# VectorE copies the last two turned chunks of the softmax weights in both cross attentions

## The edit

ScalarE copies banks 4 and 5 (eight chunks) of each tile's turned weights. Bank 6 (two chunks) is copied by VectorE, with a semaphore of its own, after the maxima of the next tile and before the take of the tile before.

```diff
                     for k in ks:
-                        if k % 4 == 0:
-                            pe.wait_ge(self.copied, len(parts) * b + k // 4 + 1)
+                        if k == 8:
+                            pe.wait_ge(self.rest_copied, b + 1)
+                        elif k % 4 == 0:
+                            pe.wait_ge(self.copied, 2 * b + k // 4 + 1)
                         m = pe.matmul(PS[:, 7, 0:D], pT[:, k, :], self.valued[:, k, :], start=k == 0, stop=k == KC - 1)
...
                 def copy_weights(self, act, do, b):
-                    for n, (ks, halves) in enumerate(parts):
+                    for n, (ks, halves) in enumerate(parts[:2]):
                         act.wait_ge(self.turned, len(parts) * b + n + 1)
                         do(act.activation(pT[:, ks[0]:ks[-1] + 1, :].rearrange("p k i -> p (k i)"), PS[:, 4 + n, 0:len(ks) * P], ACT.Copy), self.copied, lag=1)
+
+                def copy_rest(self, dve, do, b):
+                    ks = parts[2][0]
+                    dve.wait_ge(self.turned, len(parts) * (b + 1))
+                    do(dve.tensor_copy(pT[:, ks[0]:ks[-1] + 1, :].rearrange("p k i -> p (k i)"), PS[:, 6, 0:len(ks) * P]), self.rest_copied)
...
                         self.normalise(dve, do, b, 1)
                         if b + 1 < NB:
                             self.maxima(dve, do, b + 1, 1)
+                        self.copy_rest(dve, do, b)
                         if b:
                             self.take(dve, do, b - 1)
```

More of the change, by code:

```diff
@@ L1691, in __init__ @@
                     self.keys, self.scores_of, self.valued, self.biased, self.rq, self.plain, self.bank_free = keys, scores_of, valued, biased, rq, plain, bank_free
-                    self.scored, self.free, self.less_max, self.exped, self.weights, self.turned, self.copied, self.out, self.taken = (sem(name + n) for n in (
-                        "_scores", "_sc_free", "_max", "_exp", "_weights", "_p_turned", "_p_copied", "_out", "_taken"))
+                    self.scored, self.free, self.less_max, self.exped, self.weights, self.turned, self.copied, self.rest_copied, self.out, self.taken = (sem(name + n) for n in (
+                        "_scores", "_sc_free", "_max", "_exp", "_weights", "_p_turned", "_p_copied", "_p_rest_copied", "_out", "_taken"))
                 def near(self, b):
@@ L1951, in ffn_up_pe @@
                     pe.wait_ge(a0.exped, 2 * NB)
-                    pe.wait_ge(a0.copied, len(parts) * NB)
+                    pe.wait_ge(a0.copied, 2 * NB)
+                    pe.wait_ge(a0.rest_copied, NB)
                 if half:
@@ L2400, in spline_pe @@
                 pe.wait_ge(hc_c, 2)
-                pe.wait_ge(a1.copied, len(parts) * NB)
+                pe.wait_ge(a1.copied, 2 * NB)
                 for b in range(NB):
```

## What the kernel has to compute

```python
# layer 0: 16 heads of 16, relative position bias
scores = jnp.einsum('bhtd,bhsd->bhts', q, k) + bias
weights = jax.nn.softmax(scores, axis=-1)
attn = jnp.einsum('bhts,bhsd->bhtd', weights, v)
attn = jnp.transpose(attn, (0, 2, 1, 3)).reshape(B, T, D) @ wo
...
# layer 1: 16 heads of 64, a null key and value in front of the 77, l2-normed q and k
sim = jnp.einsum('bhid,bhjd->bhij', q, k) * SCALE
attn = jax.nn.softmax(sim.astype(jnp.float32), axis=-1).astype(sim.dtype)
out = jnp.einsum('bhij,bhjd->bhid', attn, v)
out = out.transpose(0, 2, 1, 3).reshape(b, -1, INNER) @ Wout
out = layer_norm(out, g_out)
```

## The kernel as it stood

| | |
|---|---|
| time, median of 2 runs | 492.33 us (481.02 and 503.65) |
| profiled execution, its own time | 481.33 us |
| its span on the slowest core | 479.5 us (cores 471.4 to 479.5) |
| PE busy | 404.7 us, 84% |
| DVE busy | 313.5 us, 65% |
| ACT busy | 216.4 us, 45% |
| weighing, L1721 | 80 matmuls 20.9 us and 80 matmuls 19.8 us |
| copies of the turned chunks, L1739 | ACT, 24 instructions, 11.2 us |
| first cross attention's tiles | about 222 to 258 us |
| second cross attention's tiles | about 398 to 434 us |

### One profiled run, no edit

How to read it: one execution, slowest core, us unless ns; L and a number is a source line. 1 busy time by engine, 2 the same in 40 slices (tenths; PEclk the granted TensorE clock), 3 DMA queues, 4 the chain that set the end, 5 groups by cost and what they waited for, 6 DMA issues and landing times.

```text
span 479.5 us, 6806 instructions; the slowest of 8 cores (471.4 to 479.5 us)
## 1 busy us (share of the span) xinstructions
PE 404.7 (84%) x2231; PEld 308.4 (64%) x2231; DVE 313.5 (65%) x855; ACT 216.4 (45%) x602; POOL 70.6 (15%) x88
## 2 busy tenths in 40 slices
PE   8997998979889998488997888899999886995940
PEld 3555547879776488455785377578888775883520
DVE  1797867848997794637678987474604326486766
ACT  1586247675633432352784753122223376871200
POOL 7960204511028200001011000000000000002000
PEclk9998999989999959779799999999999897998585
DMA  7730000000032167570000506000000000000001
GB/s 173 172 124 1 1 0 1 1 3 1 1 108 69 31 132 193 92 196 1 2 0 1 167 11 169 7 1 1 0 0 1 0 2 1 1 1 0 2 0 44
DMA packets 22852, 20.52 MB, mean 43 GB/s; under 512 B 10523, under 2 KB 21304, under 8 KB 22304
## 3 DMA queue, kind: packets, MB, share of 16 engines
q1 hardware_dynamic: 22656, 20.04, 16.0%
q0 software_dynamic: 160, 0.04, 0.3%
HBM read 19.51 MB, written 0.56 MB: 42 GB/s over the span
## 4 chain that ended last, share of the span: by engine, by line
PE 34%; DVE 14%; ACT 6%; issue 3%; ACTq 0%; DVEq 0%
PE PS L2193 6%; PE PS L2200 6%; PE PS L1721 5%; PE PS L1703 3%; PE PS L2281 2%; ACT sc L1731 2%; PE PS L2157 2%; PE PS L2658 2%; DVE sc L1767 1%; PE PS L2273 1%; PE PS L304 1%; PE PS L1712 1%; PE PS L1834 1%; PE PS L1996 1%; PE PS L2171 1%
## 5 line engine op out<-in xcount | busy, mean ns | idle before, releaser
L2193 PE MATMUL PS<-bias,bk 128*128 128x256 f32 x128 | 32.8, 381 | 1.5 <-ACT bias L310 1.5
L2200 PE MATMUL PS<-bv,xvw 128*128 128x256 f32 x128 | 32.5, 379 | 0.0
L2234 ACT ACTIVATE xvw<-PS 128x256 f32<-128x256 f32 x32 | 12.3, 384 | 40.8 <-PE PS L2193 40.7
L2550 POOL TENSOR_TENSOR resid<-xa,bet 128x512 f32<-128x512 f32 x2 | 2.5, 1267 | 176.3 <-DVE xa L262 176.3
L1731 ACT ACTIVATE sc<-PS,minus_max,rq 128x78 f32<-128x78 f32 x64 | 25.7, 433 | 5.4 <-DVE minus_max L1760 5.3
L2193 PEld LDWEIGHTS PS<-bias,bk 128*128 128x128 f32 x128 | 24.0, 190 | 5.1 <-ACT bias L310 2.0
L2200 PEld LDWEIGHTS PS<-bv,xvw 128*128 128x128 f32 x128 | 24.3, 190 | 3.4
L1721 PE MATMUL PS<-xvw,pT 128*128 128x256 f32 x80 | 20.9, 417 | 0.2 <-ACT pT L1739 0.2
L1721 PE MATMUL PS<-O,pT 128*128 128x256 f32 x80 | 19.8, 402 | 0.2 <-ACT pT L1739 0.2
L1170 DVE SCALAR_TENSOR_TENSOR branch<-ywq,midw,branch 128x512 f32<-128x512 f32 x24 | 18.6, 775 | 0.3
L1721 PEld LDWEIGHTS PS<-xvw,pT 128*128 128x128 f32 x80 | 16.2, 209 | 3.6 <-issue 1.2
(11 more groups left out here) (491 smaller groups left out, 1042.6 us busy)
## 6 DMA issues: line engine op xcount, KB each, us to landing
bk<-in_L_xattn_Wkv SPq DMA_DIRECT2D x1, 2048.0 KB
bv<-in_L_attn_k SPq DMA_DIRECT2D x1, 2048.0 KB, 12.5
bk<-in_L_attn_kT SPq DMA_DIRECT2D x1, 2048.0 KB, 8.7
bv<-in_L_attn_v SPq DMA_DIRECT2D x1, 2048.0 KB, 10.3
bias<-biasrow SPq DMA_DIRECT2D x16, 77.0 KB, 5.4
ywq<-in_L_ffn_w1T SPq DMA_DIRECT2D x1, 1024.0 KB, 6.0
ywo<-in_L_ffn_w2T SPq DMA_DIRECT2D x1, 1024.0 KB, 9.7
ywq<-in_L_xattn_Wq SPq DMA_DIRECT2D x1, 1024.0 KB, 10.0
```

The costliest lines, as they stand in the source:

```text
L2193: m = pe.matmul(PS[:, 4 + k % 2, 0:W], bk[:, c, n * P:(n + 1) * P], xsT[:, c, half * W:(half + 1) * W], start=c == 0, stop=c == ND - 1)
L2200: m = pe.matmul(PS[:, 6 * half + i, 0:D], gl[:, k % 3, i * P:(i + 1) * P], bv[:, n, :], start=n == 0, stop=n == BC - 1)
L2234: do(act.activation(gl[:, k % 3, :], PS[:, 4 + k % 2, 0:W], ACT.Gelu), b_g)
```

## Timing with the edit

The edit cost 0.85% of the run time.

The changed kernel takes 485.21 us (median of 11 runs, 484.66 to 487.17), the kernel before 481.58 us (median of 10): a ratio of 1.0085, 95% interval [1.0066, 1.0104], which on 481.58 us is 3.2 to 5.0 us more. Executions in which the cores of a die were granted a lower TensorE clock, and the 503.65 us quoted ahead, are left out of every ratio here, and of an experiment's profile of such an execution only the cores at a granted clock of at least 0.91 are read.

The account below looks back on a forecast made before the run. TensorE was taken as mostly the limit in middle tiles, VectorE near each attention's end; 2.0 us in the second attention and 1.4 plus some 0.6 in the first, about 4 on 481.0 to 481.3, gave 485.0 us, between 480.5 and 490.5.

Parts of the forecast that it names:

- the last tile of the second attention: Second attention, last tile: VectorE's copy and the take of tile 2 come before the weighing, about 0.42 + 0.42 us.
- its 4 us: Both attentions together: about 4 us more, on the 481.0 to 481.3 us of the faster executions.
- ScalarE's gain: ScalarE without its smallest copy: about 0.3 us less per tile, counting perhaps once or twice per attention.
- The take of tile 1: Second attention, tile 2: VectorE's take of tile 1 moves from 421.68 to about 423.1, 1.4 us later.
- 1.4 + 0.9 - 0.3 = 2.0: Second attention, us: 1.4 for the later take, 0.9 in the last tile, less 0.3 of ScalarE.
- The first attention: Same order there: the take waits for turnings and copy, 1.4 us; some 0.6 us in the last tile and one before.
- The way to the other side: Takes have slack and ScalarE's 0.3 us counts in all eight tiles: 2.4 us less, 478.8 us; no own chance.

## Review

### Why the prediction was nearly right in its sum and where it missed

The main cause: VectorE takes its work in program order, and the new copy, which waits for the end of the turnings (TensorE's transposes of the softmax weights), was put ahead of the take (VectorE's reading of the result bank) of the tile before, which was ready first. In tile 2 of the two attentions the take starts 1.83 and 1.82 us after the turnings start, where it started 0.27 us after them. TensorE needs that take to weigh the next tile (to multiply its values by the turned weights into the same bank), and VectorE's own normalisations queue behind it. With the order of the two steps swapped and all the work left in place, 4.11 of the 4.74 us that the two attentions had lost (from the start of tile 1's turnings to the first TensorE work behind them) came back, and the whole kernel went from 1.0085 [1.0066, 1.0104] to 1.0032 [1.0007, 1.0057] of the time before.

The Trainium skill says in "Trainium Architecture — The Big Picture" (section "Inside one NeuronCore") that each engine has its own instruction stream and that they synchronise only through semaphores. By that rule, a wait at the head of VectorE's stream holds all that stands behind it there; the trace agrees, with VectorE idle for the last 1.2 us before the copy of tile 2 in the second attention (420.96 to 422.16) while the take behind it had its input.

The points of the prediction:

- **The time, and the step that failed.** 485.0 us was forecast, 485.21 measured. The step of the sum that failed is the last tile of the second attention: 0.9 us was put for VectorE's copy and take ahead of its weighing, and 1.29 was measured, as told below. The forecast also failed in its direction: it counted its 4 us from executions at 481.0 to 481.3 us, beside a median of 492.33 given for the kernel before, and read against that median 485.0 is a gain. It put 0.92 on "within 2%" and 0.05 on slower, where its own sum said slower by 0.8%, and the measured interval lies wholly above 1. A sum that comes out on one side should be told as that direction. That the total came so near is in part luck: from tile 1 on the two attentions lost 4.74 us where 4.0 were summed, and the way from the first attention to tile 1 of the second, which the sum left at nothing, was 1.48 us shorter in the profiled execution after, where seven of the eight cores were granted the full clock in tile 0 and seven of the eight before were not.
- **ScalarE's gain was said to be 0.3 us a tile, counting once or twice per attention.** Right from tile 1 on: its copies went from 1.36 to 1.09 us, and leaving the third copy out altogether shortened these stages of the two attentions by 0.35 and 0.28 us.
- **The take of tile 1 was to move by 1.4 us, and the chain with it.** Right, and a little small: it moved by 1.55 us, and from tile 2's turnings to tile 3's there are 1.46 us more in the second attention and 1.52 in the first. What was left out is the hand-over: the copy starts 0.10 us after the turnings end, and the take 0.04 us after the copy.
- **In the last tile, 0.42 + 0.42 us were to come ahead of the weighing, "1.4 + 0.9 - 0.3 = 2.0" in the second attention.** This term was mis-sized, 0.9 for 1.29 us (1.71 to 3.00 from the start of the last tile's turnings to that of its weighing). The two instructions, copy and take, are 0.84 us of it as said. The rest is 0.20 us of three gaps (0.10 from the turnings to the copy, 0.04 to the take, 0.06 to the weighing), 0.17 us because the weighing had begun before the modelled end of the last turning (428.94 in the timeline, where the chain's 429.10 was taken for its start), and 0.09 us by which the last six turnings end later behind the start of the first four. So that attention paid 2.48 us up to the last weighing, and 2.58 to the next work. The last tile in the kernel before, timeline, slowest core:

```profile
427.24 0.60 PE L1712 MATMUL PS<-ident,sc 128*128 128x128 f32 x4
...
428.23 0.88 PE L1712 MATMUL PS<-ident,sc 128*128 128x128 f32 x6 [0.39 <-DVE sc L1767]
...
428.94 4.48 PE L1721 MATMUL PS<-O,pT 128*128 128x256 f32 x20
```

- **The first attention was to pay 1.4 us, and 0.6 us more in the last tile and a tile before.** Right: 1.52, and 0.29 in tile 1 and 0.36 from the last turnings to the next TensorE work, 2.16 us from the unrounded starts. The end of the turnings that it worked with, 246.75, is 246.76 by the rows. In tile 1 it is the weighing again that waits for the late take (timeline of the changed kernel, slowest core):

```profile
239.50 2.86 PE L1723 MATMUL PS<-xvw,pT 128*128 128x256 f32 x12 [0.30 <-DVE xb L1781]
```

- **The way to the other side, that the takes have slack and ScalarE's 0.3 us counts in all eight tiles.** Neither holds: the wait ahead of the takes, added alone to the kernel before, cost 3.02 us from tile 1 on, and the third copy left out saved only 0.63 of the 1.6 us that 0.27 in each of those six tiles would make.

Of the 4.74 us, the wait makes about 3.0 (that wait alone added to the kernel before). The other 1.7 us are the difference to that run: by the rows, the copy's 0.42 us in front of the take with the gap behind it, less the little that ScalarE gains.

### What to carry to other kernels

When work moves from one engine to another, look at what it waits for and at what already stands behind that place in the new engine's program: an instruction of 0.42 us cost each attention 1.5 us between its last two tiles, because it brought a wait with it into a queue with ready work. Put the step that has its input ahead of the step that must wait, above all if another engine needs the former. And before paying anything to free an engine, read in which tiles that engine is waited for: here ScalarE was worth 0.6 us from tile 1 on, of the 1.6 us that six copies of 0.27 us seem to promise.

### What the runs showed that was not expected

The stages are far steadier than the times: over eight cores, the way from tile 2's turnings to tile 3's was 5.83 us on every core before and 7.28 to 7.29 us after in the second attention. Two executions of the kernel with the take first agreed to 0.01 us in every median of a stage over the cores read, while the whole kernel's ratio needed an interval 0.5% wide. A small change is better sized from such stages of all cores than from the kernel's time, if what lies outside them is read as well.

Tile 0 and, on one core, the last weighing are the exception, and there the granted clock differs. In tile 0 of the second attention twelve weighing multiplications took 4.23 us on a core of the kernel before where the clock was 0.68 of full speed from 404 to 412 us, and 2.75 us on another that was granted all of it there. In the last weighing of the second attention the slowest core after was granted 0.73 of full speed, between its levels of 2.4 and 1.2 GHz; another core was granted all of it (views of the stretches: stretch, its length, busy time of each engine, granted clock, DMA).

```profile
431.10:437.40 6.30, 6.30 (x22) 5.22 (x23) 3.35 (x15) 0.00 (x0) 1.26 (x1) 0.73 0.00 0
```

```profile
427.70:432.10 4.40, 4.40 (x21) 3.83 (x22) 3.32 (x15) 0.00 (x0) 0.59 (x1) 1.00 0.00 0
```

The same twenty multiplications took 6.1 us from their start to the next work on the one, and 4.42 us on the other seven cores. Ahead of the drop that TensorE had waited 1.04 us for the take, but so it had on the other seven, so these rows don't show what brought it on.

A hand-over between engines leaves a visible gap here: 0.10 us from the end of the last tile's turnings to VectorE's copy, 0.06 us from VectorE's take to the weighing, and 0.04 us between those two instructions of VectorE. The Trainium skill, in "Perfetto Trace Analysis" (section "Per-engine timelines"), says that the propagation of an engine's semaphore comes after the end that the profiler reports; the trace agrees, with 0.06 us between the end of the take at 430.61 + 0.42 = 431.03 and the weighing at 431.09. The three gaps made 0.20 of the 1.29 us that the last tile of the second attention lost, which a sum of durations alone leaves out.
